# PSUM given out by bank, singly or in pairs, in a planned four-attention kernel

## The chip, the cores and the metric

The kernel runs on one core of a Trainium2 chip. The metric is the device time of one execution in microseconds (us), the median of several runs.

## The reference

The input is 16 sequences of 256 tokens by 128 features. Four attention layers, each with a feed-forward layer behind it, are applied in order, always as `x = x + f(layernorm(x))`:

```python
x = x + _L0_attn_a_ref(...)   # "band": 16 heads of 64, RoPE, a band of 128 keys back, biases
x = x + _L0_ffn_ref(...)      # 384 hidden, silu(gate) * up, integer weights
x = x + _L0_attn_b_ref(...)   # "causal": 16 heads of 8, RoPE, causal mask
x = x + _L0_ffn_ref(...)
x = x + _L1_attn_a_ref(...)   # "chunk": 16 heads of 8, RoPE, chunks of 64 tokens
x = x + _L1_ffn_ref(...)      # 352 hidden, inputs rounded to a 4-bit grid in blocks of 16
x = x + _L1_attn_b_ref(...)   # "lowrank": 16 heads of 8, no mask, biases
x = x + _L1_ffn_ref(...)      # "end"
```

## The kernel before

A unit is one sequence in one of five kinds: band, causal, chunk, lowrank, end; there are 80 units, in the order of the kinds. A unit of a later kind begins with the feed-forward layer that stands ahead of its attention (called its forward): ffn0 for causal and chunk, ffn1 for lowrank and end. The work of a unit is cut into steps, and a step that uses several engines gives a part to each:

- forward: `xn` (norm, POOL L922), `xT` (transpose, PE L1350), `low` (split into high and low part, ACT L1007 and DVE L1142), `ffn` 1 and 2 (PE, then tanh on ACT L1023 or L1025), `hid` 1 and 2 (DVE L1166 and L1167). In a forward with ffn1, `xq` and `quant` also round to the 4-bit grid on DVE and POOL (L623 to L633), and `ffn` 3 is a transpose (PE L1373).
- finish: `down` (PE, into x by DVE L1184) and the statistics of x.
- operands: `xn`, `xT`, `low`, then `qk`, `rope`, `cast`, `v`; the small kinds send their q and k through DRAM into a stack (`stack`, by the SP queue).
- maxima: `score` fills on PE, each reduced to row maxima by one DVE instruction (L1201), then `parts` on POOL (L937 to L940).
- back: `nm` (transpose of the negated maxima, PE L1542, copied to nmT by ACT L1007), `S` (scores again, PE, with exp on ACT L1087) and `V` (probabilities times values into ctx_ps).
- tail: for band `den` (PE L1563), `rden`, four `scale` (DVE L1285) and `out`; for the others two `ctx` (PE L1584, DVE L1290 and L1291), `ctxT` (PE L1590) and `out` (into x by DVE L1299).

Nearly all matmuls are recorded at the helper's line L1309. Four stages run at once: while unit u is in its back stage, later units are in their operands or forward, and each stage takes its units in order. hT, the hidden buffer of ffn0, exists once, so `down` of a unit must have read it before `hid` 1 of the next may write it.

The order of the work of every engine is fixed ahead of time by a planner in Python, `make_plan`. It walks through all steps with a table of durations (`work`) and of dependencies (`needs`). Of the steps whose inputs are known, an engine takes the one with the lowest rank:

```python
rank = start + PER_UNIT * u - LEAD["pool" if eng == "sp" else eng][stage][UNITS[u][0]]
```

`LEAD` is a table of numbers by engine, stage and kind; a larger one puts a step further ahead. The planner's output is a list of steps for each engine, and it is those lists that the chip runs.

PSUM has eight banks of 512 words. Two hold `ctx_ps`; the other six are three slots of two banks, and every PE step other than `V` is a fill that takes a whole slot, whatever it writes. The planner takes the slot that is free first. A slot is free when the last reader of its fill has raised `slot_free[slot]`, and PE waits for that in `take`. The readers are those of `released_by`: DVE for `xT`, `ffn` 1 and 2, `down`, `score` and `out`, ACT for `nm`, `S` and `v`. In the feed-forward of ffn0 the reader of `ffn` 1 is `hid` 1, that is L1167.

Of the kernel before, what the change touches and what calls it, by code (L numbers as in the profile page):

```python
# [52 lines left out]
SLOTS = 3  # L53

# [98 lines left out]
def needs(u, step, eng):  # L153
# [115 lines left out]
    if eng == "sp" and name == "stack":  # L269
# [19 lines left out]
        "tail": {"band": -1.574, "causal": 26.104, "chunk": 10.753, "lowrank": -0.884},  # L289
        "finish": {"causal": -2.336, "chunk": -0.206, "lowrank": -0.262, "end": -0.693},  # L290
# [5 lines left out]
    "act": {  # L296
        "tail": {"band": 53.895, "causal": 17.872, "chunk": 17.73, "lowrank": 16.182},
        "finish": {"lowrank": -10.956, "end": -33.98},
        "forward": {"causal": -0.537, "chunk": 17.288, "lowrank": 1.988, "end": 21.987},
        "operands": {"band": -1.911, "causal": -2.563, "chunk": -3.605, "lowrank": 4.31},  # L300
        "back": {"band": 0.035, "causal": -3.733, "chunk": 11.32, "lowrank": 7.631},
    },
    "dve": {
        "tail": {"band": 24.321, "causal": 37.26, "chunk": 2.316, "lowrank": -0.51},
        "finish": {"causal": -16.196, "chunk": -16.754, "lowrank": -16.243, "end": -0.226},
        "forward": {"causal": 0.613, "chunk": 33.846, "lowrank": 11.755, "end": -4.652},
        "operands": {"band": 33.419, "causal": -10.053, "chunk": 2.99, "lowrank": 16.104},
        "maxima": {"band": 32.94, "causal": 14.633, "chunk": 16.275, "lowrank": 22.45},
    },
    "pool": {  # L310
        "tail": {"band": 8.427, "causal": 6.479, "chunk": -24.474, "lowrank": 9.213},
        "finish": {"causal": -25.627, "chunk": -19.656, "lowrank": -10.06, "end": 52.839},
        "forward": {"causal": 8.336, "chunk": -6.534, "lowrank": 23.043, "end": 42.583},
        "operands": {"band": 1.34, "causal": -30.392, "chunk": 23.562, "lowrank": 10.007},
        "maxima": {"band": 33.498, "causal": 30.314, "chunk": 6.896, "lowrank": 39.8},
    },
}
PER_UNIT = 0.01
# [56 lines left out]
def make_plan():  # L375
# [5 lines left out]
    held = [[] for _ in range(SLOTS)]  # L381
    left = sum(len(q) for q in queues.values())

    while left:
        known = [(done[of[-1]] if of else 0.0, s) for s, of in enumerate(held) if not of or of[-1] in done]
        slot_at, slot = min(known) if known else (None, None)
        pick = None
        for eng in ENGINES:
            best = None
            for stage in STAGES:  # L390
# [9 lines left out]
                if eng == "pe" and step[0] in FRONT_FILLS + BACK_FILLS:  # L400
                    if slot is None or any(w not in done for w in opens[u, step]):
                        continue
                    start = max(start, slot_at + WAKE[eng])
# [49 lines left out]
def build(nc, a, out):  # L453
    ctx = ExitStack()
    with ctx:
# [100 lines left out]

        slots = ps("slots", [P, SLOTS, 1024])
        ctx_ps = ps("ctx_ps", [P, TILES, 512])
# [15 lines left out]
        slot_free = [sem(f"slot_free{i}") for i in range(SLOTS)]  # L574
# [252 lines left out]
        def slot(u, step):  # L827

            return slots[:, SLOT[u, step][0], :]

        def free_sem(u, step):
            return slot_free[SLOT[u, step][0]]
# [866 lines left out]
```

## Time and profile before

| | |
|---|---|
| median of 3 runs | 2160.3 us (2159.53 to 2160.73) |
| the profiled execution | 2163.22 us, of which the span from first to last instruction is 2161.4 us |
| PE busy | 1786.3 us (83%) |
| DVE busy | 1348.4 us (62%) |
| POOL busy | 978.4 us (45%) |
| ACT busy | 801.5 us (37%) |
| mean granted TensorE clock | 0.94 |

PE is TensorE's matmuls, PEld its weight loads, DVE VectorE, ACT ScalarE, POOL GpSimd, SP the queue that issues DMAs. The granted clock is a share of full speed, 2.4 GHz. Shares of the whole span are means over stages with different limits.

### The profile page before, as it was taken

What the parts mean: (1) busy time and instruction counts of PE and PEld (TensorE: products, weight loads), DVE (VectorE), ACT (ScalarE), POOL (GpSimd) and SP (SyncE); (2) the same over time, 40 slices, a digit from 0 to 9 for tenths busy, and PEclk for the clock granted to TensorE, in tenths of its full rate; (3) what the DMA queues carried; (4) which work ended last, traced back from release to release, by engine and by line L of the source; (5) the groups of instructions that cost most, each with busy time, mean ns of one, the idle gap of its engine ahead of it and who ended that gap; (6) DMA issues with size and microseconds to landing.
All of it is one profiled execution on the core that took longest, in us unless ns stands there. A gap on an engine that the chain in (4) does not pass through costs nothing.

```text
span 2161.4 us, 51722 instructions
## 1 busy us (share of the span) xinstructions
PE 1786.3 (83%) x21261; PEld 1250.1 (58%) x21261; DVE 1348.4 (62%) x2749; ACT 801.5 (37%) x1298; POOL 978.4 (45%) x1362
## 2 busy tenths in 40 slices
PE   2899999999999998878999997777776778888883
PEld 2566666666666666655555555666666455555553
DVE  5744445555545543574555655677776788888873
ACT  0233333333333332324444444233343444444441
POOL 1523222333332222453333335589987555555543
PEclk9999999999999999989999999889988888888886
DMA  4000000000000000023323332233433122222200
GB/s 160 1 2 1 1 1 2 1 1 1 1 1 1 1 1 1 16 48 75 70 74 74 74 74 60 55 75 82 90 80 70 46 61 64 64 65 65 64 21 8
DMA packets 167465, 89.54 MB, mean 41 GB/s; under 512 B 9393, under 2 KB 165810, under 8 KB 166978
## 3 DMA queue, kind: packets, MB, share of 16 engines
q1 hardware_dynamic: 167010, 85.70, 16.7%
q8 instruction: 172, 2.82, 0.6%
q14 instruction: 59, 0.48, 0.1%
q0 software_dynamic: 224, 0.54, 0.1%
HBM read 46.36 MB, written 39.85 MB: 40 GB/s over the span
## 4 chain that ended last, share of the span: by engine, by line
PE 51%; DVE 27%; ACT 8%; issue 6%; POOL 6%; DVEq 0%; DMA 0%; POOLq 0%; ACTq 0%; SPq 0%
PE slots L1309 36%; DVE nmx L1201 11%; PE ctx_ps L1309 10%; DVE rope_part L1242 6%; ACT probs L1087 3%; DVE rope_part L1166 2%; PE slots L1584 2%; ACT ctxT L1007 1%; DVE ctxT L1285 1%; DVE rope_part L1167 1%; ACT band_va L1007 1%; ACT band_va L1023 1%; POOL band_rb L632 1%; POOL band_rb L631 1%; PE slots L1373 1%
## 5 line engine op out<-in xcount | busy, mean ns | idle before, releaser
L1201 DVE TENSOR_REDUCE nmx<-slots 128x8 f32<-128x1024 f32 (+2 forms) x352 | 408.1, 1217 | 115.0 <-PE slots L1309 113.6
L1087 ACT ACTIVATE probs<-slots 128x1024 f32<-128x1024 f32 (+1 forms) x416 | 355.7, 892 | 306.8 <-PE slots L1309 303.6
L1309 PE MATMUL slots<-band_r 64*64 64x64 bf16 (+4 forms) x5120 | 389.2, 261 | 82.4 <-DVE nmx L1201 42.0
L1309 PEld LDWEIGHTS slots<-band_r 64*128 64x128 bf16 (+2 forms) x5120 | 192.7, 120 | 252.5 <-issue 127.9
L1242 DVE SCALAR_TENSOR_TENSOR rope_part<-slots,bias_qk,rope_band 128x256 f32<-128x256 f32 x512 | 212.4, 477 | 196.9 <-PE slots L1309 173.1
L1309 PE MATMUL ctx_ps<-probs,band_va 64*32 64x64 f32 (+4 forms) x5120 | 261.2, 313 | 45.7 <-issue 22.1
L986 POOL TENSOR_TENSOR band_r<-rope_part 128x512 f32<-128x512 f32 x128 | 164.4, 1284 | 250.7 <-DVE rope_part L1242 250.7
L1309 PE MATMUL slots<-mask,ident_bf 128*128 128x256 bf16 (+1 forms) x896 | 217.9, 325 | 45.3 <-DVE nmx L1201 16.2
L1309 PEld LDWEIGHTS ctx_ps<-probs,band_va 128*32 128x32 f32 (+2 forms) x5120 | 145.2, 117 | 129.1 <-issue 66.4
L1309 PE MATMUL slots<-nmT,pick 64*128 64x256 bf16 (+2 forms) x2560 | 217.1, 240 | 0.9 <-issue 0.9
L900 POOL TENSOR_TENSOR var_eps<-mean_var,eps 128x2 f32<-128x2 f32 x128 | 29.2, 228 | 410.4 <-DVE mean_var L1129 410.4
L1309 PE MATMUL slots<-xT,band_qk 128*128 128x256 f32 x1536 | 200.0, 287 | 8.2 <-DVEq L1248 6.2
L1309 PEld LDWEIGHTS slots<-xT,band_qk 128*128 128x128 f32 x1536 | 188.7, 190 | 19.1 <-DVEq L1248 13.1
L1007 ACT ACTIVATE ctxT<-ctx_ps 128x512 f32<-128x512 f32 (+1 forms) x112 | 87.4, 781 | 171.7 <-PE ctx_ps L1309 171.7
L922 POOL TENSOR_SCALAR band_va<-x,mean_var,rstd 128x128 f32<-128x128 f32 x128 | 100.8, 794 | 88.5 <-PE slots L1350 68.4
L1007 ACT ACTIVATE band_rb<-band_r 128x512 bf16<-128x512 f32 x128 | 79.2, 630 | 156.8 <-POOL band_r L986 156.8
L1309 PEld LDWEIGHTS slots<-mask,ident_bf 128*128 128x128 bf16 x896 | 54.9, 97 | 132.0 <-issue 46.8
L1166 DVE SCALAR_TENSOR_TENSOR rope_part<-band_va,slots 128x352 f32<-128x352 f32 (+2 forms) x128 | 68.6, 536 | 82.0 <-ACT band_va L1023 57.0
L1309 PEld LDWEIGHTS slots<-nmT,pick 64*128 64x128 bf16 (+1 forms) x2560 | 102.2, 103 | 11.2 <-issue 3.0
L922 POOL TENSOR_SCALAR xn<-x,mean_var,rstd 128x128 f32<-128x128 f32 x128 | 103.6, 816 | 2.9 <-POOL rstd L901 2.8
L901 POOL TENSOR_TENSOR rstd<-var_eps,minus_half 128x2 f32<-128x2 f32 x128 | 91.2, 712 | 10.0
L631 POOL TENSOR_TENSOR band_rb<-band_rb 128x352 f32<-128x352 f32 x64 | 59.7, 932 | 78.1 <-DVEq L1177 75.4
(173 smaller groups left out, 2899.2 us busy)
## 6 DMA issues: line engine op xcount, KB each, us to landing
band_r<-scratch SPq DMA_DIRECT2D x192, 192.0 KB, 4.2
scratch<-parts SPq DMA_DIRECT2D x96, 192.0 KB, 2.2
scratch<-parts SPq DMA_DIRECT2D x96, 128.0 KB, 2.1
scratch<-parts SPq DMA_DIRECT2D x96, 64.0 KB, 1.8
x<-in_x SPq DMA_DIRECT2D x16, 128.0 KB, 2.7
out<-x SPq DMA_DIRECT2D x16, 128.0 KB, 1.8
band_r<-in_band_qk_a SPq DMA_DIRECT2D x1, 1024.0 KB, 6.3
band_r<-in_band_qk_b SPq DMA_DIRECT2D x1, 1024.0 KB, 7.9
```

Of the source, the lines that this page charges most:

```text
L631: lambda at, blocks: v.tensor_tensor(qx[:, at], qx[:, at], qp[:, at], ALU.add),
L900: link(nc.gpsimd.tensor_tensor(var_eps[:, b], mean_var[:, b, :, 1], eps[:], ALU.add))
L901: nc.gpsimd.tensor_tensor(rstd[:, b], var_eps[:, b], minus_half[:], ALU.pow).then_inc(rstd_ready, 1)
L922: nc.gpsimd.tensor_scalar(xn[:, t, :], x[:, b, t, :], mean_var[:, b, t, 0:1], rstd[:, b, t:t + 1], ALU.subtract, ALU.mult).then_inc(xn_rea ...
L986: nc.gpsimd.tensor_tensor(band_r[:, b % RING, j], part[:, 0], part[:, 1], ALU.add).then_inc(band_sum, 1)
L1007: return nc.scalar.activation(dst, src, ACT.Copy)
L1087: nc.scalar.activation(probs[:, g % 2, step[2], :, 0:width], slot(u, step).rearrange("p (a n) -> p a n", a=2)[:, :, 0:width], ACT.Exp, sca ...
L1166: link(nc.vector.scalar_tensor_tensor(g_out, t_in, 1.0, gate, ALU.add, ALU.mult))
L1201: nc.vector.tensor_reduce(dst, src, axis=AX.X, op=ALU.max, negate=True).then_inc(free_sem(u, step), 1)
L1242: nc.vector.scalar_tensor_tensor(rope_part[:, c % 2, rot, qk, :], slot(u, step)[:, o:o + TOK], bias_qk[:, j, 2 * qk + rot:2 * qk + rot + 1 ...
L1309: return nc.tensor.matmul(o, lhsT, rhs, start=start, stop=stop, skip_group_check=shared)
L1584: last = nc.tensor.transpose(B[:, g * P:(g + 1) * P], ctxT[:, g, t * P:(t + 1) * P], ident[:])
```

## The change

The six banks are given out one by one. A fill that fits in one bank (`narrow`) takes one; every other fill takes a pair of neighbouring banks, as before. Each pair and each bank has a semaphore of its own, nine instead of three. A wide fill waits for the last fills of both of its banks, which may be two waits. A narrow fill takes, of the banks that are free at its start, the one whose partner is taken for longest, so that two narrow fills share a pair. The table `LEAD` is new, and `PER_UNIT` goes from 0.01 to 0.0173, so the order of the work differs on every engine. The `qk` fill of lowrank is written to one bank instead of two halves of a pair; its instructions are the same.

```diff
+BANKS = 2 * SLOTS
+UNKNOWN = 1e18
...
     "pe": {
-        "tail": {"band": -1.574, "causal": 26.104, "chunk": 10.753, "lowrank": -0.884},
+        "tail": {"band": 0.053, "causal": 16.648, "chunk": 1.519, "lowrank": -0.783},
...
-        "forward": {"causal": 9.636, "chunk": -0.478, "lowrank": 0.173, "end": -1.16},
-        "operands": {"band": 4.447, "causal": 7.702, "chunk": 18.901, "lowrank": 57.299},
-        "maxima": {"band": 15.183, "causal": -0.256, "chunk": 0.135, "lowrank": -1.548},
-        "back": {"band": -2.437, "causal": -0.43, "chunk": -0.634, "lowrank": -1.541},
+        "forward": {"causal": 21.136, "chunk": 12.977, "lowrank": 0.485, "end": -1.308},
+        "operands": {"band": 11.07, "causal": 5.185, "chunk": 23.555, "lowrank": 52.58},
+        "maxima": {"band": 23.731, "causal": 1.042, "chunk": 0.747, "lowrank": -1.55},
+        "back": {"band": -1.475, "causal": 0.828, "chunk": -1.613, "lowrank": -1.566},
...
     "dve": {
-        "tail": {"band": 24.321, "causal": 37.26, "chunk": 2.316, "lowrank": -0.51},
+        "tail": {"band": 33.325, "causal": 22.644, "chunk": 9.294, "lowrank": 24.333},
...
-        "forward": {"causal": 0.613, "chunk": 33.846, "lowrank": 11.755, "end": -4.652},
+        "forward": {"causal": 29.764, "chunk": 64.997, "lowrank": 34.416, "end": -2.045},
...
-        "maxima": {"band": 32.94, "causal": 14.633, "chunk": 16.275, "lowrank": 22.45},
+        "maxima": {"band": 51.455, "causal": -10.891, "chunk": 10.591, "lowrank": 51.297},
...
+def narrow(kind, step):
+    name = step[0]
+    if name == "v":
+        return kind != "band"
+    if name == "qk":
+        return kind == "lowrank"
+    if name == "ffn":
+        return step[1] == 2 and AHEAD[kind] == "ffn0"
+    return name in ("xT", "down", "nm", "den", "rden", "ctx", "ctxT", "out")
...
-            slots[u, step] = slot, len(held[slot])
-            held[slot].append(released_by(u, step))
+            if narrow(UNITS[u][0], step):
+                free_now = [i for i in range(BANKS) if at[i] < UNKNOWN and at[i] + WAKE["pe"] <= start]
+                first = max(free_now, key=lambda i: (at[i ^ 1], -i))
+                taken, sem = [first], SLOTS + first
+            else:
+                first = min(range(0, BANKS, 2), key=lambda i: (max(at[i], at[i + 1]), i))
+                taken, sem = [first, first + 1], first // 2
...
-                    at, filled = SLOT[u, step]
-                    if filled:
-                        pe.wait_ge(slot_free[at], filled)
-                    return slots[:, at, :]
+                    for i, filled in SLOT[u, step][3]:
+                        pe.wait_ge(slot_free[i], filled)
+                    return slot(u, step)
```

## Rows read from the trace of the kernel before

**Rows 1.** The page: busy time, and the granted clock in 40 slices.

```profile
PE 1786.3 (83%) x21261; PEld 1250.1 (58%) x21261; DVE 1348.4 (62%) x2749; ACT 801.5 (37%) x1298; POOL 978.4 (45%) x1362
PEclk9999999999999999989999999889988888888886
```

**Rows 2.** Busy time by stage: from:to and its length, then each engine, clock, DMA.

```profile
50.00:820.00 770.00, 716.25 (x6522) 491.20 (x6524) 408.20 (x880) 251.34 (x390) 240.85 (x295) 1.00 0.01 2
820.00:1030.00 210.00, 175.60 (x1716) 127.53 (x1714) 113.33 (x257) 69.53 (x131) 82.48 (x122) 0.94 0.17 39
1030.00:1280.00 250.00, 228.50 (x2686) 136.06 (x2685) 142.56 (x264) 116.46 (x189) 94.88 (x149) 1.00 0.32 71
1280.00:1400.00 120.00, 90.57 (x1710) 72.74 (x1708) 75.19 (x181) 43.49 (x79) 61.18 (x98) 0.94 0.27 61
1400.00:1620.00 220.00, 162.44 (x4269) 143.58 (x4270) 170.45 (x397) 84.38 (x154) 198.54 (x265) 0.90 0.37 82
1620.00:1750.00 130.00, 89.93 (x1259) 65.13 (x1260) 92.39 (x187) 47.78 (x80) 80.37 (x114) 0.84 0.26 58
1750.00:2050.00 300.00, 243.72 (x2454) 158.69 (x2452) 251.72 (x420) 148.22 (x221) 167.37 (x240) 0.88 0.26 64
```

**Rows 3.** What PE waited for, whole span: total us, times, longest.

```profile
PE slots L1309 <- DVE nmx L1201: 63.9, 124, 1.6
PE slots L1309 <- DVE rope_part L1167: 26.7, 25, 1.8
PE slots L1373 <- POOL band_r L633: 24.6, 5, 11.5
PE slots L1542 <- DVE rope_part L1167: 3.3, 3, 1.4
```

**Rows 4.** The same for 1280 to 1400 us.

```profile
PE slots L1309 <- DVE rope_part L1167: 11.4, 12, 1.8
PE slots L1542 <- DVE rope_part L1167: 1.4, 1, 1.4
```

**Rows 5.** One round of a run of forwards: start, duration, instruction, idle before it.

```profile
870.62 1.63 PE L1309 MATMUL slots<-xTf,int_gu 128*128 128x256 f32 x12
872.08 0.38 PE L1350 MATMUL slots<-ident,band_va 128*128 128x128 f32 x2
873.18 0.69 DVE L1167 TENSOR_TENSOR rope_part<-rope_part,slots 128x512 f32<-128x512 f32 x1
873.92 0.60 PE L1309 MATMUL slots<-mask,ident_bf 128*128 128x512 bf16 x2 [1.46 <-DVE rope_part L1167]
874.42 0.42 DVE L1167 TENSOR_TENSOR rope_part<-rope_part,slots 128x256 f32<-128x256 f32 x1
875.74 1.60 PE L1309 MATMUL slots<-int_d,rope_part 128*128 128x128 f32 x12
```

**Rows 6.** What PE waited for from 50 to 820 us.

```profile
PE slots L1309 <- DVEq L1248: 7.0, 37, 0.5
PE slots L1309 <- ACT probs L1087: 6.0, 26, 0.3
PE slots L1309 <- DVE nmx L1201: 5.9, 29, 0.4
PE slots L1563 <- DVE nmx L1201: 4.9, 13, 0.4
```

**Rows 7.** Transposes of the forwards with ffn0, 985 to 1285, then 1285 to 1375.

```profile
L1350 PE MATMUL slots<-ident,band_va x14: 272/300/331, 1002.2 to 1267.0; 128*128 128x128 f32 x14
L1350 PE MATMUL slots<-ident,band_va x18: 269/272/476, 1298.0 to 1370.8; 128*128 128x128 f32 x18
```

**Rows 8.** One lowrank unit: its row maxima and the PE fills beside them.

```profile
1933.30 5.74 DVE L1201 TENSOR_REDUCE nmx<-slots 128x4 f32<-128x1024 f32 x5
1934.58 0.39 PE L1309 MATMUL slots<-band_r 64*128 64x256 bf16 x4 [0.74 <-DVE nmx L1201]
1937.97 0.39 PE L1542 MATMUL slots<-ident_bf,nm 128*128 128x128 bf16 x2 [0.74 <-DVE nmx L1201]
```

**Rows 9.** What PE waited for from 1750 to 2050 us.

```profile
PE slots L1309 <- DVE nmx L1201: 24.4, 33, 0.7
PE slots L1542 <- DVE nmx L1201: 8.0, 11, 0.7
```

**Rows 10.** DVE's forward pieces in a causal unit, and its row maxima.

```profile
1125.26 6.88 DVE L1201 TENSOR_REDUCE nmx<-slots 128x8 f32<-128x1024 f32 x6 [2.65 <-PE slots L1309]
1135.71 0.42 DVE L1142 TENSOR_TENSOR xTf<-slots,xTf 128x256 fp32r<-128x256 f32 x1 [3.57 <-ACT xTf L1007]
1139.22 0.69 DVE L1166 SCALAR_TENSOR_TENSOR rope_part<-band_va,slots 128x512 f32<-128x512 f32 x1 [1.19 <-ACT band_va L1023]
1139.94 0.69 DVE L1167 TENSOR_TENSOR rope_part<-rope_part,slots 128x512 f32<-128x512 f32 x1
```

**Rows 11.** The chain that ended last, one step between two engines.

```profile
1938.38 0.02 issue
```

More of the change, by code:

```diff
@@ L295 @@
+        "finish": {"causal": -1.268, "chunk": -1.763, "lowrank": -0.469, "end": -0.693},
+        "forward": {"causal": 21.136, "chunk": 12.977, "lowrank": 0.485, "end": -1.308},
+        "operands": {"band": 11.07, "causal": 5.185, "chunk": 23.555, "lowrank": 52.58},
+        "maxima": {"band": 23.731, "causal": 1.042, "chunk": 0.747, "lowrank": -1.55},
+        "back": {"band": -1.475, "causal": 0.828, "chunk": -1.613, "lowrank": -1.566},
     },
     "act": {
-        "tail": {"band": 53.895, "causal": 17.872, "chunk": 17.73, "lowrank": 16.182},
@@ L298 @@
[L298 to L301, printed above, removed]
+        "tail": {"band": 20.81, "causal": 36.797, "chunk": 9.974, "lowrank": 1.294},
+        "finish": {"lowrank": -66.856, "end": -29.706},
+        "forward": {"causal": 0.319, "chunk": 47.04, "lowrank": -2.752, "end": 56.237},
@@ L302 @@
+        "operands": {"band": -7.184, "causal": -23.156, "chunk": -1.794, "lowrank": -20.328},
+        "back": {"band": 10.859, "causal": -1.254, "chunk": 43.566, "lowrank": 41.299},
     },
     "dve": {
-        "tail": {"band": 24.321, "causal": 37.26, "chunk": 2.316, "lowrank": -0.51},
-        "finish": {"causal": -16.196, "chunk": -16.754, "lowrank": -16.243, "end": -0.226},
-        "forward": {"causal": 0.613, "chunk": 33.846, "lowrank": 11.755, "end": -4.652},
-        "operands": {"band": 33.419, "causal": -10.053, "chunk": 2.99, "lowrank": 16.104},
@@ L308 @@
-        "maxima": {"band": 32.94, "causal": 14.633, "chunk": 16.275, "lowrank": 22.45},
+        "tail": {"band": 33.325, "causal": 22.644, "chunk": 9.294, "lowrank": 24.333},
+        "finish": {"causal": -46.92, "chunk": -42.965, "lowrank": -54.796, "end": -2.437},
+        "forward": {"causal": 29.764, "chunk": 64.997, "lowrank": 34.416, "end": -2.045},
+        "operands": {"band": 6.881, "causal": -24.453, "chunk": 10.07, "lowrank": 25.639},
+        "maxima": {"band": 51.455, "causal": -10.891, "chunk": 10.591, "lowrank": 51.297},
@@ L309 @@
     },
     "pool": {
[L311 to L315, printed above, removed]
-    },
-}
-PER_UNIT = 0.01
+        "tail": {"band": -4.593, "causal": -1.18, "chunk": -15.007, "lowrank": 1.511},
@@ new lines @@
+        "finish": {"causal": -52.689, "chunk": -19.288, "lowrank": -10.141, "end": 45.445},
+        "forward": {"causal": -12.696, "chunk": 8.918, "lowrank": 43.825, "end": 47.643},
+        "operands": {"band": -13.656, "causal": -41.866, "chunk": 44.658, "lowrank": 27.135},
+        "maxima": {"band": 75.917, "causal": 13.67, "chunk": 7.559, "lowrank": 40.61},
+    },
+}
+PER_UNIT = 0.0173
+def narrow(kind, step):
[7 more added lines that the diff above has]
+    return name in ("xT", "down", "nm", "den", "rden", "ctx", "ctxT", "out")
@@ L380, in make_plan @@
     order, slots = {eng: [] for eng in ENGINES}, {}
-    held = [[] for _ in range(SLOTS)]
+    held, counts = [None] * BANKS, [0] * (SLOTS + BANKS)
     left = sum(len(q) for q in queues.values())
     while left:
-        known = [(done[of[-1]] if of else 0.0, s) for s, of in enumerate(held) if not of or of[-1] in done]
-        slot_at, slot = min(known) if known else (None, None)
+        at = [0.0 if fill is None else done.get(released_by(*fill), UNKNOWN) for fill in held]
+        wide_at = min(max(pair) for pair in zip(at[0::2], at[1::2]))
+        narrow_at = min(at)
         pick = None
@@ L400, in make_plan @@
                 if eng == "pe" and step[0] in FRONT_FILLS + BACK_FILLS:
-                    if slot is None or any(w not in done for w in opens[u, step]):
+                    slot_at = narrow_at if narrow(UNITS[u][0], step) else wide_at
+                    if slot_at == UNKNOWN or any(w not in done for w in opens[u, step]):
                         continue
@@ L414, in make_plan @@
         if eng == "pe" and step[0] in FRONT_FILLS + BACK_FILLS:
-            slots[u, step] = slot, len(held[slot])
-            held[slot].append(released_by(u, step))
+            if narrow(UNITS[u][0], step):
[5 more added lines that the diff above has]
+                taken, sem = [first, first + 1], first // 2
+            waits = {held[i]: None for i in taken if held[i] is not None}
+            slots[u, step] = first, sem, counts[sem], tuple((slots[fill][1], slots[fill][2] + 1) for fill in waits)
+            counts[sem] += 1
+            for i in taken:
+                held[i] = u, step
         free[eng] = start + time
```

23 lines of the change are left out of this document (12 added, 11 removed).

## The prediction

> **What bounds the kernel now.** I read the page first: PE is busy 83% of the span, no other engine is above 62%, and the granted clock is full or nearly so in the first half and lower in the second [rows 1]. A mean of 83% doesn't say who sets the time where, so the second view is the busy time by stage [rows 2]. The reader is to see different limits in it. From 50 to 820 us, the band stage, PE is busy 716.25 of 770 us, so 54 us is all that can be won there without taking matmuls out. From 1030 to 1280 (causal) it is 228.50 of 250. From 1400 to 1620 (chunk, with the forwards of lowrank) POOL is the limit, 198.54 of 220, and PE only 162.44. From 1750 to 2050 (lowrank) DVE leads with 251.72 of 300. Between them lie stretches in which no engine is near full: 820 to 1030 (PE 175.60 of 210), 1280 to 1400 (90.57 of 120) and 1620 to 1750 (89.93 of 130).
>
> The third view is what PE waited for [rows 3]. PSUM slots show up in it as waits for the reader of an older fill. Row maxima (L1201) end 63.9 us of such waits and the hidden product L1167 ends 26.7 and 3.3 us. The change can only take away a wait where at least one of the three slots was held by a narrow fill and the next fill finds a bank or a pair free once two narrow ones share. So for each group the question is who held the slots; the timeline tells it.
>
> **Part one: runs of forwards.** One round is shown [rows 5]. PE fills ffn 1 and ffn 2 (x12, from 870.62), then xT of the next unit (872.08). Those are three fills in three slots, two of them narrow. The next step is an S fill, which finds no slot and waits 1.46 us until L1167 (873.18, 0.69 us) has read ffn 1. After the change ffn 2 and xT share a pair, the third pair is empty, and the S fill starts when xT ends, near 872.46 and not 873.92. The fill after it is down at 875.74, which needs the second L1167, done at 874.42 + 0.42 = 874.84. With S taking 875.74 - 873.92 = 1.82 us, down would be reached at 874.28 and begins at about 874.9. So at the same order 875.74 - 874.9 = 0.84 us of the 1.46 is kept and 0.6 turns into a wait for data; if the new order puts another fill between, all 1.46 is. There are 28 such waits, 26.7 + 3.3 = 30.0 us [rows 3]. Times 0.84 / 1.46 that makes 17.3 us. The bounds are 0, if the order gives the third pair to another wide fill, and 30.0. I take 17.
>
> **Part two: band.** Once per band unit den (L1563) waits 0.4 us for a row maximum, 13 times, 4.9 us [rows 6]. Ahead of it on PE stand the v fill, the wide score fill and a narrow xT; den is narrow and can share with that xT. PE is the limit there, so I take all of it, 5 us. The other slot waits of the stage, 7.0 + 6.0 + 5.9 us, are wide fills behind wide fills (28 of a unit's 33 fills are wide: 8 qk, 2 v, 6 score, 8 S, 4 scale). Bounds 0 and 23.8.
>
> **Part three: the order.** Chunk's forwards can begin once the first causal units are finished. In the old run only 14 / 2 = 7 of them lie in the causal stretch and 18 / 2 = 9 are packed into 1298 to 1371 [rows 7]. The new PE lead of chunk's forward (12.977 against -0.478) is now above causal's maxima and back instead of just below them, and on DVE it is first of all (64.997). More forwards should then be done among the causal units, where PE idles 21.5 of 250 us, 8.6%. The stretch 1280 to 1400 idles 29.4 of 120. At 8.6% it would idle 10.3, so 19.1 us is the upper end; 11.4 + 1.4 of it are L1167 waits that part one has priced [rows 4], which leaves 6.3. I take 6; bounds 0 and 19.1. From 1620 to 1750 PE idles 40.1 of 130; at the 18.8% of the lowrank stretch it would be 24.4, a gap of 15.7. PE's leads for lowrank hardly move, so I take a third, 5 us, with 0 and 15.7 as ends.
>
> **What I price at nothing.** The chunk stretch: POOL is busy 198.54 of 220 us, POOL touches no slot, and its steps are the same; its idle time, 21.5 us, is the upper end. The last stretch: PE waits there for POOL's rounding, 24.6 us in 5 waits of up to 11.5 [rows 3], which is data; it stays. Two waits ahead of a wide fill: narrow fills number 16 x (5 + 10 + 10 + 10 + 2) = 592, so at most 296 wide fills get a second wait. No row shows its price; the nearest is the 0.02 us "issue" between two engines in the chain [rows 11], so between 0 and 6 us; PE's queue mostly runs ahead of its matmuls and I take 0.
>
> The lowrank stretch is the one I am least sure of. PE waits 24.4 + 8.0 us for row maxima there [rows 9]. For one unit DVE reduces five scores without a pause (5.74 us), and each PE fill of 0.39 us waits 0.74 for the next slot [rows 8]. All three slots hold scores, which are wide, nm only takes the slot that a score gives back, and DVE, not the slot, sets the pace. So 0; bounds 0 and 32.4.
>
> The Trainium skill, Perfetto Trace Analysis, Optimization Strategy, says that the same gap repeating on an engine that ought to be full can mean too little PSUM for the next tile. By that rule the 0.74 us gaps are a lack of slots and 32.4 us more would go, where the DVE row says that they would not; it is the second rival below.
>
> **The sum.** 17 + 5 + 6 + 5 = 33 us. The profiled execution took 2163.2 us (span 2161.4 and 1.8 around it), so 2130; the median of the runs is 2.9 us below it, so 2127 us, 1.5% faster.
>
> **Rivals.**
>
> 1. No gain. The slots were never what mattered: PE's waits move to the data behind them (0.6 of 1.46 us does already in part one), and the new order trades one stage for another. Against it speaks that den and the S fill of the round shown wait for a slot alone [rows 5, 6]. It gives 2160 us. Chance 0.09.
>
> 2. The lowrank stretch gains too. If maxima of the next unit are mixed with S fills of this one, PE has something to do in the 0.74 us gaps and the round (nm comes 11 times in 300 us [rows 9], so 27.3 us, of which DVE is busy 251.72 / 300 x 27.3 = 22.9 [rows 2]) shrinks. For it: DVE has 48 us idle in that stretch, and its leads change much (tail -0.51 to 24.333). Against it: three pairs for wide fills are as few as before. Worth 32 us: 2095. Chance 0.17.
>
> 3. Slower, through DVE's order in the causal stretch. DVE now puts the forwards (29.764 and 64.997) ahead of tail (22.644) and of row maxima (-10.891); before, tail was first and maxima were ahead of causal's forward. A forward's DVE work is 0.42 + 0.69 + 0.69 [rows 10] and the second pair of hid, 0.42 + 0.42 (L1167 of it in [rows 5], L1166 as long), 2.64 us. If it comes in between scores, all three pairs are full, and behind the waiting score fill on PE stand all S and V fills, for which ACT waits. Uncovered it costs 16 x 2.64 = 42 us: 2169. The cover is DVE's idle time, 107 of 250 us, and now the run of maxima begins after a wait of 2.65 us [rows 10], in which a forward would fit. It decides once over 33 / 2.64 = 12.5 of 16 units are hit. Chance 0.15.
>
> The forecast as told keeps 0.59. Its own range is 2105 to 2150: from the bounds of part one (minus 17, plus 13) and part three. For the range I go to the second rival with some of its bounds and to the third: 2085 to 2170. What a measurement of this kernel can tell from no change is about 0.2%, or 4 us. Faster by more than that: nearly all of 0.59 and 0.17, 0.75. Within it: 0.10. Slower: 0.15.
>
> **What would show it.** In the waits of the kernel after: the L1167 waits of L1309 and L1542 fall from 30 us to under 13; L1563 no longer waits for L1201; more than 7 chunk forwards start in the causal stretch; the chunk stretch still has POOL busy at 90%; the lowrank round stays near 27.3 us and its 32.4 us of waits for L1201 remain. The prediction is wrong if L1167 waits are merely renamed to waits for data, if the lowrank round falls to 25 us (then rival two), or if PE's waits for L1201 in the causal stretch grow by tens of us (rival three).

## The result and the profile after

The kernel after takes 2156.1 us (median of 16 runs, 2152.1 to 2160.6) against 2160.8 us of the kernel before on the same chip (16 runs). The ratio is 0.9978, interval 0.9970 to 0.9987: faster by 0.22%, 4.7 us. The forecast was 33 us. The time is inside the range of 2085 to 2170, the size is not right, and the rest of this document is about where 28 us of expected gain went.

The profiled execution took 2154.5 us, its span is 2152.7 us. First the page's busy times, then the busy time by stage in the same stretches as [rows 2] (from:to and length, then each engine, clock, DMA):

```profile
PE 1792.9 (83%) x21261; PEld 1260.4 (59%) x21261; DVE 1335.3 (62%) x2749; ACT 800.2 (37%) x1298; POOL 977.0 (45%) x1362
```

```profile
50.00:820.00 770.00, 715.18 (x6586) 495.00 (x6588) 405.27 (x880) 253.88 (x394) 241.64 (x295) 0.99 0.01 2
820.00:1030.00 210.00, 182.07 (x1944) 122.69 (x1942) 115.83 (x232) 80.08 (x142) 83.72 (x122) 0.97 0.23 53
1030.00:1280.00 250.00, 218.34 (x2494) 135.39 (x2490) 139.44 (x268) 107.08 (x177) 92.97 (x145) 0.99 0.29 66
1280.00:1400.00 120.00, 96.63 (x1992) 84.66 (x1990) 81.16 (x215) 45.68 (x89) 69.33 (x113) 0.91 0.30 68
1400.00:1620.00 220.00, 169.75 (x4294) 148.07 (x4294) 179.28 (x385) 84.80 (x153) 190.45 (x259) 0.84 0.34 81
1620.00:1750.00 130.00, 93.10 (x977) 63.61 (x978) 98.88 (x199) 50.15 (x80) 82.96 (x116) 0.82 0.21 49
1750.00:2050.00 300.00, 246.39 (x2438) 159.08 (x2436) 232.65 (x418) 147.05 (x219) 166.19 (x239) 0.90 0.28 63
```

Against [rows 2] three stretches stand out. From 1030 to 1280 us PE is less busy than before (218.34 against 228.50). From 1400 to 1620 us POOL, the limit there before, is less busy (190.45 against 198.54), DVE is busier, and the granted clock is only 0.84 of 2.4 GHz. From 1750 to 2050 us DVE is less busy (232.65 against 251.72).

The third view is what PE waited for over the whole span, as in [rows 3]. L1338, L1229, L1195, L1170, L1401 and L1378 are the lines that were L1309, L1201, L1167, L1142, L1373 and L1350; L1378 is the line of the transposes further down:

```profile
PE slots L1338 <- DVE nmx L1229: 40.9, 102, 1.8
PE slots L1338 <- DVE xT L1170: 33.4, 16, 4.0
...
PE slots L1338 <- DVE rope_part L1195: 20.2, 21, 1.5
```

The waits for row maxima fell (63.9 us before), the waits for the hidden product fell less than forecast, from 30.0 to 20.2 us, and a wait is new among the largest: 33.4 us for `low` (xT, L1170; 8.0 us before), up to 4.0 us at a time.

Where time was won is best seen in milestones, the start of the same PE instruction in each kernel. They are taken from one profiled execution of each kernel, and those lie 8.7 us apart before and after where the medians lie 4.7 apart, so a few us of any difference in them are chance. They are the first and last starts of the transposes of the forwards and of ctxT. For the chunk and causal forwards of the kernel after these are the rows (count, ns min/median/max, first to last start), from 830 to 1080, then from 1080 to 1285, then from 1285 to 1375 us, as in [rows 7]:

```profile
L1378 PE MATMUL slots<-ident,band_va x24: 270/272/422, 832.2 to 927.5; 128*128 128x128 f32 x24
```

```profile
L1378 PE MATMUL slots<-ident,band_va x18: 270/272/273, 1090.7 to 1277.5; 128*128 128x128 f32 x18
```

```profile
L1378 PE MATMUL slots<-ident,band_va x22: 270/272/273, 1296.9 to 1370.0; 128*128 128x128 f32 x22
```

Two transposes are one forward. There are 12 until 927.5 us and then none for 163 us. After that come 9, and 11 more are packed into the last burst, where it was 9 before [rows 7]. The table puts these points beside those of three experiments that are told below:

| start on PE, us | before | after | e1 | e4 | e8 |
|---|---|---|---|---|---|
| first causal forward | 837.8 | 832.2 | 834.0 | 834.5 | 835.1 |
| last causal forward | 958.2 | 1152.1 | 949.4 | 1157.7 | 950.4 |
| last causal ctxT | 1314.3 | 1294.7 | 1300.9 | 1300.3 | 1303.1 |
| last chunk forward | 1370.7 | 1369.9 | 1356.3 | 1371.3 | 1366.3 |
| last chunk ctxT | 1669.9 | 1636.2 | 1650.1 | 1665.9 | 1629.7 |
| last lowrank forward | 1683.0 | 1689.3 | 1663.2 | 1679.0 | 1682.9 |
| last lowrank ctxT | 2114.4 | 2109.9 | 2093.0 | 2109.4 | 2103.4 |
| end of span | 2161.4 | 2152.7 | 2139.9 | 2156.3 | 2146.6 |

The attentions of the kernel after are 19.6 us ahead at the last causal unit and 33.7 us ahead at the last chunk unit. Its forwards are not: the last chunk forward starts within 1 us of where it did before, and the last lowrank forward 6.3 us later. Whatever finished early was followed by forwards that were due anyway, and at the last lowrank unit 4.5 us of the lead is left. The new order mostly borrowed time: the attentions went first, and the forwards came later.

### The profile page after: what moved, and what is told of

Read it like the earlier page. It is cut to its first block, busy times and chain, and to the rows that moved or that the text cites. A ratio compares the mean times of both kernels' runs of the same rounds, so it can differ in the third digit from the quotient of the medians.

```text
span 2152.7 us, 51774 instructions
## 1 busy us (share of the span) xinstructions
PE 1792.9 (83%) x21261; PEld 1260.4 (59%) x21261; DVE 1335.3 (62%) x2749; ACT 800.2 (37%) x1298; POOL 977.0 (45%) x1362
## 4 chain that ended last, share of the span: by engine, by line
PE 47%; DVE 33%; POOL 7%; issue 6%; ACT 4%; DVEq 0%; DMA 0%; POOLq 0%; SPq 0%; ACTq 0%
PE slots L1338 34%; DVE nmx L1229 12%; PE ctx_ps L1338 9%; DVE rope_part L1270 6%; DVE rope_part L1194 2%; POOL band_rb L659 1%; POOL band_rb L658 1%; ACT ctxT L1035 1%; PE slots L1401 1%; POOL band_r L660 1%; DVE band_rb L653 1%; DVE band_rb L650 1%; DVE ctxT L1314 1%; PE slots L1617 1%; DVE band_va L653 1%
## 5 line engine op out<-in xcount | busy, mean ns | idle before, releaser
L1229 DVE TENSOR_REDUCE nmx<-slots 128x8 f32<-128x1024 f32 (+2 forms) x352 | 410.1, 1216 | 190.8 <-PE slots L1338 188.1
L1338 PE MATMUL slots<-band_r 64*64 64x64 bf16 (+4 forms) x5120 | 381.8, 261 | 50.8 <-DVE nmx L1229 17.5
L1338 PEld LDWEIGHTS slots<-band_r 64*128 64x128 bf16 (+2 forms) x5120 | 190.2, 121 | 222.3 <-issue 138.7
L1338 PE MATMUL ctx_ps<-probs,band_va 64*32 64x64 f32 (+4 forms) x5120 | 251.2, 302 | 29.6 <-ACT ctxT L1035 10.7
L1338 PE MATMUL slots<-mask,ident_bf 128*128 128x256 bf16 (+1 forms) x896 | 218.1, 325 | 41.2 <-DVE nmx L1229 18.1
L1338 PE MATMUL slots<-xT,band_qk 128*128 128x256 f32 x1536 | 200.4, 288 | 8.8 <-DVEq L1276 6.0
L1338 PEld LDWEIGHTS ctx_ps<-probs,band_va 128*32 128x32 f32 (+2 forms) x5120 | 143.7, 114 | 108.8 <-issue 42.2
L1338 PE MATMUL slots<-nmT,pick 64*128 64x256 bf16 (+2 forms) x2560 | 204.1, 234 | 0.0
L1338 PEld LDWEIGHTS slots<-xT,band_qk 128*128 128x128 f32 x1536 | 189.2, 190 | 19.5 <-DVEq L1276 12.7
L1338 PEld LDWEIGHTS slots<-mask,ident_bf 128*128 128x128 bf16 x896 | 54.9, 97 | 122.8 <-issue 43.0
L1019 POOL TENSOR_TENSOR small_d<-rope_part,parts 128x512 f32<-128x512 f32 x48 | 55.4, 1155 | 111.1 <-ACT parts L1035 110.8
L965 POOL CAST nm<-nmx 128x64 bf16<-128x64 f32 x64 | 18.9, 295 | 189.9 <-DVE nmx L1229 177.8
L1338 PEld LDWEIGHTS slots<-nmT,pick 64*128 64x128 bf16 (+1 forms) x2560 | 98.3, 104 | 5.9
L1194 DVE SCALAR_TENSOR_TENSOR rope_part<-band_va,slots 128x352 f32<-128x352 f32 (+2 forms) x128 | 68.6, 536 | 46.8 <-ACT band_va L1053 20.5
```

What stands on the lines that cost most here:

```text
L1019: nc.gpsimd.tensor_tensor(small_d[:], small_r, parts[:, 0], ALU.subtract).then_inc(rest1, 1)
L1194: link(nc.vector.scalar_tensor_tensor(g_out, t_in, 1.0, gate, ALU.add, ALU.mult))
L1229: nc.vector.tensor_reduce(dst, src, axis=AX.X, op=ALU.max, negate=True).then_inc(free_sem(u, step), 1)
L1338: return nc.tensor.matmul(o, lhsT, rhs, start=start, stop=stop, skip_group_check=shared)
```

## The experiments

Twelve kernels were run in three groups, each beside the kernel before on its chip. Its median was 2157.9 us in the first group (e1 to e4, 22 runs), 2158.1 in the second (e5 to e8, 25 runs) and 2160.4 in the third (e9 to e12, 15 runs). Ratios are to these.

In most of them a fixed list of steps for each engine is walked through with the planner's durations, and only the banks are given out anew, by the rules of the change. That is `replay(order)`. `slots_plan()` is the planner of the kernel before with its own table, and gives its lists. `make_plan()` is the planner after.

### e1: the banks alone

```diff
-ORDER, SLOT, MODEL_END = make_plan()
+ORDER = slots_plan()[0]
+SLOT, _, MODEL_END = replay(ORDER)
```

> Every engine runs the lists of the kernel before, step for step; only the fills are laid out by bank, singly and in pairs. Theory A (banks give a part, and the new order gives it back later): the waits of part one and two shrink, so the band round falls from 50.6 to about 50.2 us, the runs of forwards lose some 8 us, and the time is 10 to 15 us under before, 2146 to 2151 us. Theory B (banks never mattered, rival one): 2160 us, the waits for the hidden product are merely renamed. The prediction's own parts one and two together would give 22 us, 2139 us.

Measured: 2141.6 us (2138.7 to 2142.3, 6 runs), ratio 0.9919, 0.9904 to 0.9935. Every engine does the steps of the kernel before in their old order; banks and semaphores alone differ. That gains 0.81%, some 17 us, more than the first theory's 10 to 15. The change as a whole gains 0.22%, so the new lists cost 0.59%, 13 us.

The milestones place the gain: 3.8 us up to the first causal forward, 8.8 up to the last one, 13.4 at the last causal ctxT, 19.8 at the last chunk ctxT, 21.5 at the end, where the medians say 17. No stretch gives anything back. The 5.0 us between the first two points are for the most part not the forwards' banks: e6 (told below), in which every fill of a forward still takes a pair, needs 116.1 us between them, e1 115.4 and the kernel before 120.4. The granted clock between them was 0.94 in both e6 and e1 and 0.90 in the kernel before.

The forecast's own place for the gain did not give it. This is the burst of forwards of [rows 5] in e1 (start, duration, instruction, idle before it; L1482, L1522 and L1339 are L1309, L1350 and L1167 of before):

```profile
866.65 0.38 PE L1522 MATMUL slots<-ident,band_va 128*128 128x128 f32 x2
868.47 0.61 PE L1482 MATMUL slots<-mask,ident_bf 128*128 128x512 bf16 x2 [1.45 <-DVE rope_part L1339]
```

The S fill behind xT still waits 1.45 us for the hidden product (1.46 before). The whole span says the same:

```profile
PE slots L1482 <- DVE rope_part L1339: 30.1, 27, 1.9
```

30.1 us in 27 waits, as before (30.0 in 28). ffn 2 and xT do not share a pair: in e1's plan ffn 2 of this round sits in bank 4, beside a `down` in bank 5, and xT goes to bank 2, into an empty pair. At the start of xT no partner of a taken bank was free: bank 5 was held by `down`, whose reader the planner counts until the statistics behind it are done too.

### e2 and e11: each table on the other machine

e2 is the kernel before with the new `LEAD` and `PER_UNIT`, with three slots. e11 is the kernel after with the old ones.

```diff
 e2, in the kernel before
-PER_UNIT = 0.01
+PER_UNIT = 0.0173
 e11, in the kernel after
-PER_UNIT = 0.0173
+PER_UNIT = 0.01
 (and LEAD of the other kernel in each)
```

> The kernel before with the new table and the new weight per unit, three slots as before. If the new table holds a better order of its own, this is near or under 2156 us. If the table only fits the banks it was made for, the lists that come out for three slots are others and worse: 2200 us or more.

> The changed kernel with the old table and the old weight per unit, so that the planner makes new lists for banks from the old leads. If the old leads were good in themselves, near banks alone, 2141 us. If a table only fits the machine it was searched for, as the new table did on three slots (2378 us), the lists are worse: 2200 us or more.

Measured: e2 2378.0 us, ratio 1.1016 (1.0995 to 1.1037). e11 2237.9 us, ratio 1.0369 (1.0354 to 1.0383). Each table fits only the rules that it goes with. Planned with the new rules, the old table is 3.7% slower than before, while the old lists with the new banks (e1) are 0.8% faster. So a table is no set of priorities that means something by itself; the lists are what is good or bad. PE's largest wait in e11:

```profile
PE slots L1338 <- DVE nmx L1229: 100.1, 159, 4.1
```

Row maxima hold PE there for 100.1 us (63.9 before). Why these two plans come out as they do is open.

### e3: `low` ahead of the token rounding in the chunk stretch

In the kernel after DVE has `xq` 0 (the 4-bit rounding of a forward's tokens, L650 to L657) ahead of `low` of the attention, for which PE's fills wait. e3 is the kernel after with those two exchanged in 12 places of DVE's list. The banks are given out anew, and two fills get another one; nothing else differs.

```diff
+        if dve[i][2] == ("xq", 0) and dve[i + 1][2] == ("low", False):
+            dve[i], dve[i + 1] = dve[i + 1], dve[i]
```

> The changed kernel with twelve pairs of neighbours exchanged on DVE: the low part of an attention's input now comes ahead of the rounding of tokens. Theory A says that the chunk round grew from 18.9 to 20.4 us because the qk matmuls wait for that low part behind about 4 us of rounding, and then run at the lower clock: the round falls back to 19 us or so, 12 rounds by 1.5 us, 15 to 18 us in all, 2139 us. Theory C, that POOL (141 of 164 us busy) or the later start of the forwards sets that round, says 2156 us, no change; the planner's own durations also see no difference.

Measured: 2150.3 us (11 runs), ratio 0.9963, 0.9948 to 0.9977, and 0.9978 for the kernel after. The gain, 0.15% or 3 us, is a fraction of the 15 to 18 us that were expected, and the two intervals overlap, so it may also be nothing. First one round of the kernel after, in the timeline (all engines, lines left out):

```profile
1492.20 1.94 POOL L658 TENSOR_TENSOR band_rb<-band_rb 128x352 f32<-128x352 f32 x2
...
1492.79 0.38 ACT L1035 ACTIVATE xT<-slots 128x256 fp32r<-128x256 f32 x1
...
1494.21 1.99 POOL L659 TENSOR_TENSOR band_rb<-band_rb 128x352 f32<-128x352 f32 x2
...
1494.49 0.93 DVE L653 TENSOR_TENSOR band_va<-band_va 128x256 f32<-128x256 f32 x1
...
1495.46 0.90 DVE L656 TENSOR_SCALAR band_va<-band_va 128x256 int32<-128x256 int32 x1
...
1496.39 0.83 DVE L657 TENSOR_SCALAR band_va<-band_va 128x256 f32<-128x256 f32 x1
...
1497.37 0.42 DVE L1170 TENSOR_TENSOR xT<-slots,xT 128x256 fp32r<-128x256 f32 x1
...
1497.94 1.41 PE L1338 MATMUL slots<-xT,chunk_qkv 128*128 128x256 f32 x5 [1.44 <-DVE xT L1170]
```

ACT has copied xT at 1493.17; `low` could start there and starts at 1497.37, because the rounding stands ahead of it. From 1400 to 1620 us PE waits 21.9 us in 9 waits for `low` in the kernel after. In e3 that group is gone from the top and others are there instead (L1492 is L1309 of before, L1771 is the ctxT transpose, L1555 the transpose of the rounded hidden):

```profile
PE slots L1492 <- ACT probs L1269: 10.1, 9, 1.3
PE slots L1771 <- DVE rope_part L1474: 8.3, 5, 2.3
PE slots L1555 <- POOL band_r L814: 6.3, 2, 4.2
```

10.1 + 8.3 + 6.3 = 24.7 us, where the kernel after has 2.8 us of these three: the wait moved. It is shown that the order of these two steps is not the main cause. That it costs something is likely from the trace, where the chunk rounds get shorter (below), and not certain from the times.

### e4 and e8: half of the new order each

```diff
 e4
+ORDER = splice(make_plan()[0], slots_plan()[0], 1225)
 e8
+ORDER = splice(slots_plan()[0], make_plan()[0], 1200)
```

`splice` takes what the first lists start before that time of the planner, and then the rest in the order of the second. Both have the new banks. The time lies where most causal units are done.

> The lists of the changed kernel up to the end of the causal attentions, then all that is left in the order of the kernel before, with banks throughout. Theory A: the head start of some 20 us at the last causal unit is kept, the chunk round is 18.9 us again, and the time is about 2135 to 2140 us. Theory D (the head start is only borrowed, because forwards were put off to get it, and any order must pay for them): 2150 to 2158 us.

> With banks: the lists of the kernel before up to the end of the causal attentions, then the rest in the order of the changed kernel. If the new order's loss lies in the forwards that it puts off in the causal stretch, this keeps the 14 us lead of banks alone at the last chunk forward and ends at 2140 to 2145 us. If the loss lies in the new order's chunk and lowrank stretch, it is 2150 us or more.

Measured: e4 2153.5 us, ratio 0.9973 (0.9961 to 0.9984). e8 2148.3 us, ratio 0.9960 (0.9947 to 0.9973). Against e1 the first half of the new order loses 0.54%, 12 us, and the second half 0.41%, 9 us. Together they lose 13, less than the sum, which fits a second half that profits from the head start of the first; that was not measured by itself. Neither half is better than the old order, and e8 lies between what its two theories said.

The milestones show the two losses apart. In e4 the last causal forward is at 1157.7 us, as after; the last chunk forward is 15 us later than in e1, and from there the gap stays near 16 us until the end. In e8 the last chunk ctxT is 20.4 us ahead of e1's, the last lowrank forward 19.7 us behind, and the end 6.7 us behind.

### e5 and e12: the missed pair

In e5, e1's lists are kept and the planner counts the bank of `down` and `out` free 0.42 us after the reader's start, when the kernel's semaphore is in fact raised, not after the statistics.

```diff
+        early = eng == "dve" and step in (("res",), ("out",))
+        freed[u, step, eng] = start + (0.42 if early else time) + SETTLE[eng]
```

> The lists of the kernel before, banks as in the run of banks alone, but the planner counts the bank of down and of out as free when the instruction that reads it ends (0.42 us) and not when the statistics behind it are done. Only which bank a fill gets differs. Theory E: in the run of banks alone the S fill in the runs of forwards still waits 1.45 us because xT does not get the bank beside ffn 2 (the planner misses it by 0.2 us); with the early release it does, the waits for the hidden product fall from 30 us to under 15, and the time falls by 5 to 10 us, from 2142 to about 2134. Theory F: the third pair is of no use, since the fill after S waits for the second hidden product: no more than 1 or 2 us.

e12 adds the new lists for the band stage, `splice(make_plan()[0], slots_plan()[0], 700)`.

> Early release as before, and the lists of the changed kernel for the first 14 band units only, whose round was 50.16 us against 50.30 with the old lists. 14 x 0.14 = 2 us under early release: 2137 us. If the handover between the lists costs more than that, 2139 us or more.

Measured: e5 2138.6 us, ratio 0.9912 (0.9897 to 0.9928). e12 2140.2 us, ratio 0.9913 (0.9899 to 0.9926). Neither can be told from e1. In e5 the pair is found, at every one of the forwards in this burst. These are two rounds of it, first the `down` of one with a short S fill, then one with the long S fill of [rows 5] (L1485, L1525 and L1342 are L1309, L1350 and L1167):

```profile
863.32 1.58 PE L1485 MATMUL slots<-int_d,rope_part 128*128 128x128 f32 x12 [1.48 <-DVE rope_part L1342]
...
866.11 0.38 PE L1525 MATMUL slots<-ident,band_va 128*128 128x128 f32 x2
866.33 0.59 PE L1485 MATMUL slots<-mask,ident_bf 128*128 128x512 bf16 x2
...
869.02 1.58 PE L1485 MATMUL slots<-int_d,rope_part 128*128 128x128 f32 x12 [0.81 <-DVE rope_part L1342]
...
871.82 0.38 PE L1525 MATMUL slots<-ident,band_va 128*128 128x128 f32 x2
```

```profile
PE slots L1485 <- DVE rope_part L1342: 26.5, 22, 2.4
```

The S fill starts straight behind xT. `down`, the fill behind S, then waits for the second half of the same hidden product: 0.81 us behind the long S, where the prediction had 0.6, and 1.48 us behind the short one. From one xT to the next it is 5.7 us in both. In e1 it is 6.5 us with the long S (866.65 to 873.15), 5.8 with the short one, and 5.7 in every third round, which never waited for a slot. So the pair is worth 0.8 us, 0.1 and nothing in these three. Over the whole span 30.1 us of waits become 26.5. In the traces e5 is 5.1 us ahead of e1 at the last causal forward (944.3 against 949.4) and 2.8 at the end of the span (2137.1 against 2139.9); in the times of the runs none of that can be told.

### e6, e7 and e9: the narrow fills by class

Each has e1's lists; `narrow` is true for one class alone.

```diff
 e6: of the band attentions
+    if kind != "band": return False
 e7: of the forwards: xT, ffn 2 and down
+    if step not in (("xT", True), ("ffn", 2), ("down",)): return False
 e9: all others (nm, v, ctx, ctxT, out and xT of the small attentions, qk of lowrank)
+    if kind == "band" or step in (("xT", True), ("ffn", 2), ("down",)): return False
```

> The lists of the kernel before; single banks only for the narrow fills of band units, every other fill takes a pair. Theory A: the band rounds give 15 x 0.27, 4 us, and nothing else changes: 2154 us (before 2158). If more of the 17 us of banks alone came from here, it is lower.

> The lists of the kernel before; single banks only for xT, ffn 2 and down of the feed-forward layers. It prices part one of the prediction by itself: if that part is what the prediction says, 17 us, then 2141 us; if the milestones of banks alone are right (5 us in the first run of forwards, 2 in the second, some in the causal and chunk rounds), about 2150 us.

> The lists of the kernel before; single banks only for the fills that are neither a band unit's nor xT, ffn 2 or down of a feed-forward layer: xT of the attentions, v, qk of lowrank, nm, ctx, ctxT, out of the small kinds. Theory G (the parts add up): banks alone gave 17 us, band 4 and the forwards 0 to 1, so this gives some 12 us, 2146 us. Theory H (a narrow fill only helps where a second one is there to share its pair, and the second is often a forward's): each class alone gives little, here 0 to 5 us, 2153 to 2158 us, and the sum of the three stays under 17.

Measured: e6 2154.8 us, ratio 0.9983 (0.9971 to 0.9995). e7 2157.2 us, ratio 1.0000 (0.9988 to 1.0012). e9 2156.3 us, ratio 0.9980 (0.9967 to 0.9993). The sum is 0.17 + 0 + 0.20 = 0.37%, and all three together, e1, gain 0.81%. Less than half of the gain belongs to any class by itself. The rest may come from fills of different classes sharing a pair, as they alternate on PE; it was not measured by itself.

One wait that e1 and e9 lose, and e6 and e7 keep, was not in the forecast: from 1030 to 1280 us a `ctx` fill waits for the slot of nm. In e7 it is 2.7 us in 6 waits (L1757, which is L1584 of before); e9 and e1 have none.

### e10: every wait for a bank twice

```diff
+                    for _ in range(2):
                     for i, filled in SLOT[u, step][3]:
                         pe.wait_ge(slot_free[i], filled)
```

It is e1 with 1,927 more waits on PE, all of them already met when they are reached.

> Banks alone, with every wait of PE for a bank or a pair written twice: 1927 waits more in PE's queue, ten times the 186 that the second bank of a wide fill adds. If a wait that is already met costs PE nothing, the time is that of banks alone, 2141 us. At the upper end of the prediction, 0.02 us each, it is 39 us longer, 2180 us.

Measured: 2150.2 us, ratio 0.9960 (0.9948 to 0.9973); against e1's ratio that is 0.41%, 9 us. The two intervals combined leave 4 to 13 us. Over 1,927 waits 9 us is 4.6 ns each, with 2 to 7 as bounds. In e1 186 wide fills have a second wait, so those cost about 0.9 us.

## Why the prediction was wrong in size

**The step that failed is part three, the order.** It was to gain 11 us, 6 from forwards moved into the causal stretch and 5 from 1620 to 1750 us. e1 against the kernel after says that the new order loses 0.59%, 13 us. The premise was that larger leads for the chunk forwards start more of them among the causal units. Only 5 start before 1285 us, not the 7 of before:

```profile
L1378 PE MATMUL slots<-ident,band_va x10: 271/272/273, 1167.9 to 1277.5; 128*128 128x128 f32 x10
```

What held them back was another step, `down` of a causal forward:

```profile
924.54 1.61 PE L1338 MATMUL slots<-int_d,rope_part 128*128 128x128 f32 x12
929.73 0.42 DVE L1195 TENSOR_TENSOR rope_part<-rope_part,slots 128x256 f32<-128x256 f32 x1
1087.94 1.56 PE L1338 MATMUL slots<-int_d,rope_part 128*128 128x128 f32 x12
```

The hidden product of the next forward is complete at 930.15 us, and the `down` that reads it starts at 1087.94, with no other in between. hT exists once, and the next forward's `hid` 1 may not write it before that `down` has read it. So the whole line of forwards stood still from 927 to 1091 us, whatever their own lead. Meanwhile the attentions ran through at 20 us a unit, where it was 22 with forwards among them, and the forwards that were left fell into later stretches. The prediction compared leads of one stage and did not follow the chain that a forward needs: its `down`, of another stage. Why the new table puts `down` off is open. Its PE lead (-1.268) is 2.1 and 2.3 under back and maxima of causal, but in the old table it was 1.9 and 2.1 under them (-2.336), and there the forwards went on; no run changed that lead alone.

**Rival 3 had the new order cost time, as it does, but in the wrong place.** It expected DVE's order to starve PE of row maxima among the causal units. PE waits there for them 9.4 us in 26 waits, hardly more than the 9.2 in 28 of before:

```profile
PE slots L1338 <- DVE nmx L1229: 9.4, 26, 0.5
```

Where DVE's order may have cost something is the chunk stretch (below).

**Rival 1 was the nearest.** It said that the new order trades one stage for another, and so it did: the time is 4.7 us below before, not 33. Its other half, that slots never mattered, is refuted by e1. It was given 0.09, because the order was weighed only by what it might win.

**The chunk stretch was priced at nothing, and its rounds got slower.** The eight rounds from 1417 us take 20.5 us each in the kernel after:

```profile
1417.24:1581.22 163.98, 128.15 (x3105) 112.06 (x3105) 133.21 (x288) 62.36 (x112) 141.32 (x192) 0.83 0.34 80
```

and in the kernel before 19.35 us:

```profile
1425.77:1580.58 154.81, 114.27 (x3107) 100.34 (x3106) 123.48 (x288) 61.11 (x112) 141.95 (x191) 0.93 0.35 80
```

POOL's work is the same, 141 and 142 us, and it is 86% busy, where it was 92%. DVE has 9.7 us more for the same 288 instructions, and PE has 13.9 us more at a granted clock of 0.83, where it had 0.93. DVE's order delays `low` by up to 4 us and PE waits; its clock is lower in this stretch, and its fills take longer. In e3, without that order, the same eight rounds take 19.7 us each:

```profile
1423.17:1580.55 157.38, 124.66 (x3106) 108.08 (x3104) 132.04 (x288) 62.45 (x113) 139.61 (x191) 0.85 0.36 83
```

That is 6.6 of the 9.2 us in these rounds, at nearly the same low clock, and by the medians some 3 us of it reach the end. So the order of this pair is likely one part; what lowers the clock was not tested.

**Part one, 17 us: the pair was mostly not given out, and one round stood for all.** ffn 2 and xT were to share a pair. In e1's plan they do at 4 of the 31 places where one forward with ffn0 follows another, in the kernel after at 12. e7, the forward's fills alone, gains 0 plus or minus 0.12%. Where the pair is given out, in e5, the round that the prediction worked out comes nearly as told: 0.8 us are kept (0.84 forecast) and 0.81 turn into a wait for data (0.6). But the factor 0.84 / 1.46 was laid on all 30.0 us, and in the rounds with a short S fill 0.1 us or nothing is kept. So the waits go from 30.1 to 26.5 us, with a time that can't be told from e1's. The kernel after has 20.2 us of these waits, where the tell was less than 13. Of the banks as a whole 22 us were forecast for parts one and two and 17 came, most of them in no place that the sum had named.

**Part two, 5 us: right.** 3.7 us by e6 (0.17%, with 0.05 to 0.29 as its interval), 3.8 by e1's milestone, 5.6 in the kernel after. In the kernel after den (L1590 there) waits for a row maximum once in the whole span, 0.2 us:

```profile
PE slots L1590 <- DVE nmx L1229: 0.2, 1, 0.2
```

The wait did not all go: nm (L1569) waits for a row maximum instead, 6.2 us in 13 waits from 50 to 820 us, where it was 0.4 us in one.

**Second waits, 0: right.** By e10 they cost about 0.9 us for 186, in the bounds 0 to 6.

**The lowrank stretch, 0: right in the number, wrong in the reason.** The transposes of nm follow each other every 27.3 us, as before:

```profile
L1569 PE MATMUL slots<-ident_bf,nm x22: 216/217/218, 1764.8 to 2038.2; 128*128 128x128 bf16 x22
```

Eleven units between 1764.8 and 2038.2, so 273.4 / 10 = 27.3 us. But DVE was held to pace it, and DVE's busy time fell from 251.72 to 232.65 us with the round unmoved. Nor did the 32.4 us of waits for maxima stay:

```profile
PE slots L1617 <- DVE rope_part L1320: 16.9, 11, 1.5
PE slots L1401 <- POOL band_r L660: 12.5, 11, 1.2
PE slots L1338 <- DVE nmx L1229: 10.0, 28, 0.6
```

They fell to 10.0 us (33 and 11 waits before, 28 now), and 16.9 us (7.8 before) and 12.5 us (none before) for other data are there instead. The prediction's slot-or-DVE question was put wrongly: the round moves with neither. What sets it was not settled; PE is busy 246 of 300 us and its waits change names with the order.

**The 0.74 us gaps.** These regular gaps in [rows 8] are the case for rival 2. In the kernel after they shrank to 0.6 us and less, while the round stayed. It was the order that took them, not the banks: with the banks alone, in e1, the waits for row maxima from 1750 to 2050 us are 26.9 and 7.8 us, where they were 24.4 and 8.0.

```profile
PE slots L1482 <- DVE nmx L1373: 26.9, 35, 2.0
```

The rule weighed there, the Trainium skill, Perfetto Trace Analysis, Optimization Strategy, says that such gaps can mean too little PSUM; here single banks did not take the gaps away, and where they shrank they gave no time.

**The range.** The forecast's own range, 2105 to 2150, is narrower than the bounds that it is said to come from: with parts one and three at nothing the sum is 2155. The result, 2156.1, lies outside it and inside the wide one.

**The best version.** e5, 2138.6 us, ratio 0.9912 (0.9897 to 0.9928): the old lists on the new banks, with the banks of `down` and `out` counted free when their semaphore is raised. It beats the kernel before by 0.88% and the kernel after by 0.66%; e1 and e12 cannot be told from it.

## What to carry to other kernels

When a change has a resource and an order in it, price the order by the chain that its steps depend on (here one hidden buffer and a `down` of another stage), not by the rank of the step you look at, and keep the old order on the new resource as the first experiment: it gained 0.8% where the whole change gained 0.2%. A stage that ends early is worth nothing until the later stage that shares its engine is early too, so compare milestones of every stage, not one. A wait that goes away at one slot is often the same producer's wait one fill later.

## What the runs showed of the hardware

The same DVE instruction takes two durations. These are the rounding steps on 256 words from 1425 to 1581 us (count, total us, mean ns, idle before), in the kernel before, L629:

```profile
L629 DVE TENSOR_SCALAR band_va<-band_va 128x256 int32<-128x256 int32 x8 | 2.4, 294 | 0.3
```

and in the kernel after, L656:

```profile
L656 DVE TENSOR_SCALAR band_va<-band_va 128x256 int32<-128x256 int32 x8 | 7.1, 883 | 0.3
```

From 1750 to 2050 us it is the other way round, first before, then after:

```profile
L629 DVE TENSOR_SCALAR band_va<-band_va 128x256 int32<-128x256 int32 x11 | 10.0, 908 | 0.4
```

```profile
L656 DVE TENSOR_SCALAR band_va<-band_va 128x256 int32<-128x256 int32 x11 | 3.2, 294 | 0.4
```

In the timeline of the chunk round above, the slow one lies beside POOL's own rounding, a TENSOR_TENSOR (L658 to L660). In the lowrank stretch of the kernel after the same step runs while POOL is idle for 1.66 us:

```profile
1904.46 0.73 POOL L988 TENSOR_TENSOR x<-x,const_lowrank 128x256 f32<-128x256 f32 x1
...
1906.09 0.29 DVE L656 TENSOR_SCALAR band_va<-band_va 128x256 int32<-128x256 int32 x1
...
1906.84 0.73 POOL L658 TENSOR_TENSOR band_va<-band_va 128x256 f32<-128x256 f32 x1 [1.66 <-DVEq L1164]
```

But POOL need not be idle for it. In the chunk stretch of the kernel before the fast ones lie inside POOL's norm, a TENSOR_SCALAR:

```profile
1432.45 1.58 POOL L922 TENSOR_SCALAR band_va<-x,mean_var,rstd 128x128 f32<-128x128 f32 x2
...
1435.13 1.71 POOL L922 TENSOR_SCALAR xn<-x,mean_var,rstd 128x128 f32<-128x128 f32 x2
...
1435.97 0.29 DVE L629 TENSOR_SCALAR band_va<-band_va 128x256 int32<-128x256 int32 x1
```

There DVE loses nothing, and POOL's pair of instructions takes 1.71 us where the pair before it took 1.58. Of the 32 such steps in the kernel before, 5 run with POOL idle and 11 inside the norm, all in 0.29 or 0.30 us, and 16 beside POOL's TENSOR_TENSOR, in 0.90 to 0.92.

The Trainium skill, SBUF — State Buffer, Who interferes with whom, says that VectorE and GpSimd share one pair of ports, that whoever issues first holds it for a whole instruction, and that a VectorE `tensor_scalar` can enter the mode that needs it. The traces agree in that the same step takes 0.29 us alone and about 0.9 beside POOL's TENSOR_TENSOR, and that beside POOL's norm it is POOL that loses, 0.13 us.

This adds up. L653, L656 and L657 take 0.93 + 0.90 + 0.83 = 2.66 us in the round shown, against some 1.1 us in the chunk rounds of before. The runs with the old chunk lists (e1, e4 to e7, e9, e10, e12) have 293 or 294 ns for L656's step there, and e3 and e8, with the new lists, 855 and 901 ns. So the order decides whether DVE's rounding falls beside POOL's, and a step's duration in the planner's table is not a constant.

The other thing that was not expected is the price of a wait on PE that is already met, 4.6 ns on average, small but not zero: 1,927 of them showed as 9 us.
